# First expert stage of a macaron transformer layer: weighted rows added at their destination in place of gathered running sums

## The diff under test

In the first stage alone, VectorE writes the weighted result without adding anything to it, and GpSimd scatters it with an addition at the destination; the gather of sums and its semaphore go. Before VectorE overwrites `sums`, it now waits for the scatter of the tile before. The target gets 128 spare rows behind its 4096, and a pad in partition p names spare row p, so no index is out of bounds and pads are transferred too. The spare rows are filled by one more copy in routing. The second stage is as before.

```diff
-            self.x1 = dram("after_first_moe", (N, D))
+            self.x1_slots = dram("after_first_moe", (N + P, D))
+            self.x1 = self.x1_slots[0:N, :]
...
-            self.moe("m1", self.x1, self.routing)
+            self.moe("m1", self.x1_slots, self.routing)
...
+                sp.dma_start(self.x1_slots[N:, :], x_flat[0:P, :]).then_inc(x_copied, 16)
...
-                sp.wait_ge(x_copied, 16)
+                sp.wait_ge(x_copied, 32)
...
+                nc.gpsimd.iota(spare_i[:], pattern=[[0, 1]], base=N + 1, channel_multiplier=1).then_inc(iotas, 1)
...
-                link(nc.vector.tensor_scalar(empty[:], found, 0.0, float(NOWHERE), ALU.is_equal, ALU.mult))
+                link(nc.vector.tensor_scalar(empty[:], found, 0.0, spare[:], ALU.is_equal, ALU.mult))
...
+            adds = routing is not None
...
+                def add_rows(n):
+
+                    if not (isinstance(n, int) and n == 0):
+                        pool.wait_ge(stored, n * 16)
+                    nc.gpsimd.tensor_copy(sums_at[:], self.slot_rows[:, bass.ds(n, 1), :].rearrange("p o k -> p (o k)")
+                                          ).then_inc(sums_at_set, 1)
+                    pool.wait_ge(sums_at_set, n + 1)
+                    self.hold(pool, added, n + 1)
+                    nc.gpsimd.indirect_dma_start(
+                        target, bass.IndirectOffsetOnAxis(ap=sums_at[:, 1:2], axis=0), sums[:], None,
+                        compute_op=ALU.add).then_inc(stored, 16)
...
                         if ahead:
                             gather(At(t.n + 3, None, 1 - t.par))
-                        scatter(t.n - 1)
-                        load_sums(t)
...
+                        if adds:
+                            add_rows(t.n - 1)
+                        else:
+                            scatter(t.n - 1)
+                            load_sums(t)
...
-                load_sums(At.const(0))
+                if not adds:
+                    load_sums(At.const(0))
...
+                if adds:
+                    self.hold(pool, stored, used * 16)
...
                 def accumulate(n):
+                    if adds:
+                        if not (isinstance(n, int) and n == 0):
+                            dve.wait_ge(stored, n * 16)
+                        dve.wait_ge(down_done, n + 1)
+                        nc.vector.tensor_scalar(sums[:], ps_o[:], self.slot_w[:, bass.ds(n, 1)], None,
+                                                ALU.mult).then_inc(added, 1)
+                        return
                     dve.wait_ge(sums_in, n * 16 + 16)
```

More of the change, by code:

```diff
@@ L42 @@
 GONE = 64
-NOWHERE = 8192
 SWITCH_AT = 32
@@ L209, in routing @@
             iota_ri = sb("iota_ri", [P, P], I32)
+            spare_i = sb("spare_i", [P, 1], I32)
+            spare = sb("spare", [P, 1])
             iota_ti = sb("iota_ti", [P, TILES], I32)
@@ L372, in link @@
                     dve.wait_ge(step, iv[0])
-                dve.wait_ge(iotas, 4)
-                for f, i in ((iota_e, iota_ei), (iota_r, iota_ri), (iota_t, iota_ti)):
+                dve.wait_ge(iotas, 5)
+                for f, i in ((iota_e, iota_ei), (iota_r, iota_ri), (iota_t, iota_ti), (spare, spare_i)):
                     link(nc.vector.tensor_copy(f[:], i[:]))
@@ L763, in body @@
                             gather(At(t.n + 3, None, 1 - t.par))
-                        scatter(t.n - 1)
-                        load_sums(t)
-                    when(pool, used > t.n, body, lambda: when(pool, used > t.n - 1, lambda: scatter(t.n - 1)))
+                        if adds:
[3 more added lines that the diff above has]
+                            load_sums(t)
+                    finish = add_rows if adds else scatter
+                    when(pool, used > t.n, body, lambda: when(pool, used > t.n - 1, lambda: finish(t.n - 1)))
                 gather(At.const(0), True)
                 gather(At.const(1), True)
-                load_sums(At.const(0))
+                if not adds:
+                    load_sums(At.const(0))
                 gather(At.const(2))
@@ L777, in _ @@
                 step(At.const(TILES - 1), False)
-                when(pool, used > TILES - 1, lambda: scatter(TILES - 1))
+                when(pool, used > TILES - 1, lambda: (add_rows if adds else scatter)(TILES - 1))
+                if adds:
+                    self.hold(pool, stored, used * 16)
             @block.tensor
```

## What the kernel has to compute

```python
def _L0_ffn_ref(hidden_states, gate_weight, up_weight, down_weight, topk_idx, topk_weight):
    flat_expert = topk_idx.reshape(-1)
    flat_weight = topk_weight.reshape(-1)
    perm = jnp.argsort(flat_expert)
    tok_sorted = jnp.repeat(jnp.arange(n), top_k)[perm]
    xs = x[tok_sorted]
    g = jax.lax.ragged_dot(xs, jnp.swapaxes(gate_weight, 1, 2), group_sizes)
    u = jax.lax.ragged_dot(xs, jnp.swapaxes(up_weight, 1, 2), group_sizes)
    o = jax.lax.ragged_dot(_silu(g) * u, jnp.swapaxes(down_weight, 1, 2), group_sizes)
    o = o * flat_weight[perm][:, None]
    return jnp.zeros((n, h), dtype=x.dtype).at[tok_sorted].add(o)
...
x = x + 0.5 * _L0_ffn_ref(_layernorm(x), ...)
x = x + _L0_attn_ref(_layernorm(x), wq, wk, wv, wo, inv_freq)
x = x + 0.5 * _L0_ffn_ref(_layernorm(x), ...)
```

## Where the time went without the edit

| | before |
|---|---|
| median time, us | 7307.21 |
| profiled execution, us | 7309.61 |
| its span, us | 7307.9 |
| TensorE busy, share of the span | 93% |
| VectorE, ScalarE, GpSimd busy | 58%, 32%, 25% |
| queue q1 (loads and stores issued by SyncE): MB, share of 16 DMA engines' span | 663.04, 36.9% |
| queue q0 (GpSimd's indirect transfers): MB, share | 408.00, 18.5% |

### Profiler output for the unedited kernel

The page is one execution under the profiler, slowest core; times in us unless marked ns, Lnnn a source line. Parts: engine busy times, 40 slices in busy tenths (PEclk is TensorE's granted clock), DMA queues, the critical chain, the costliest instruction groups (busy, mean ns, idle before and its releaser), DMA issues. The chain is left out here.

```text
span 7307.9 us, 118786 instructions
## 1 busy us (share of the span) xinstructions
PE 6804.5 (93%) x32880; PEld 5419.1 (74%) x32881; DVE 4245.4 (58%) x5789; ACT 2310.5 (32%) x3591; POOL 1856.2 (25%) x2164
## 2 busy tenths in 40 slices
PE   4799999999999996999997999997999999999998
PEld 2677777777777775888886777775888888888886
DVE  8665565556556555666664333435656565656554
ACT  6222222222222223555554222222322222322222
POOL 0333333333333330000000000003343433343433
PEclk9899999999999998999998999998999999999999
DMA  8877777777878852111112222227666666666664
GB/s 294 188 185 187 189 187 190 185 176 184 198 181 195 191 156 78 46 49 46 46 43 94 110 104 103 103 95 183 179 169 182 172 178 168 170 180 181 178 179 128
DMA packets 608793, 1105.31 MB, mean 151 GB/s; under 512 B 45538, under 2 KB 447458, under 8 KB 596192
## 3 DMA queue, kind: packets, MB, share of 16 engines
q1 hardware_dynamic: 462432, 663.04, 36.9%
q0 software_dynamic: 127872, 408.00, 18.5%
q10 hardware_dynamic: 18432, 33.56, 1.2%
HBM read 825.51 MB, written 306.18 MB: 155 GB/s over the span
## 5 line engine op out<-in xcount | busy, mean ns | idle before, releaser
L739 POOL DMA_INDIRECT m_xg<-normalized_rows,m_x_at x1080 | 1136.7, 1053 | 474.5 <-issue 246.2
L77 PE MATMUL m_ps_g<-m_w_hi,m_x_hi 128*128 128x512 f32 x2112 | 881.9, 418 | 94.4 <-DVE m_x_lo L957 80.6
L78 PE MATMUL m_ps_g<-m_w_lo,m_x_hi 128*128 128x512 f32 x2112 | 856.5, 406 | 0.0
L77 PE MATMUL m_ps_o<-m_w_hi,m_m_hi 128*128 128x512 f32 x2112 | 839.9, 398 | 16.9 <-DVE m_m_lo L987 11.5
L79 PE MATMUL m_ps_g<-m_w_hi,m_x_lo 128*128 128x512 f32 x2112 | 853.1, 404 | 0.0
L963 DVE SCALAR_TENSOR_TENSOR m_sums<-m_ps_o,slot_weight,m_sums 128x1024 f32<-128x1024 f32 x264 | 336.2, 1274 | 883.6 <-DMA m_sums<-after_first_moe,m_sums_at 495.9
L79 PE MATMUL m_ps_o<-m_w_hi,m_m_lo 128*128 128x512 f32 x2112 | 839.3, 397 | 0.0
L78 PE MATMUL m_ps_o<-m_w_lo,m_m_hi 128*128 128x512 f32 x2112 | 838.6, 397 | 0.0
L79 PE MATMUL m_ps_u<-m_w_hi,m_x_lo 128*128 128x512 f32 x2112 | 837.5, 397 | 0.0
L77 PE MATMUL m_ps_u<-m_w_hi,m_x_hi 128*128 128x512 f32 x2112 | 837.0, 396 | 0.0
L78 PE MATMUL m_ps_u<-m_w_lo,m_x_hi 128*128 128x512 f32 x2112 | 836.8, 396 | 0.0
(11 more groups left out here) (264 smaller groups left out, 12163.8 us busy)
## 6 DMA issues: line engine op xcount, KB each, us to landing
m_nat_gate_down<-n_L_ffn_gate_weight_dram SPq DMA_DIRECT2D x264, 512.0 KB, 11.6
m_nat_up<-in_L_ffn_up_weight_dram SPq DMA_DIRECT2D x264, 512.0 KB, 14.5
m_nat_gate_down<-n_L_ffn_down_weight_dram SPq DMA_DIRECT2D x128, 512.0 KB, 13.9
turned_down_weights<-m_turned_gate_down SPq DMA_DIRECT2D x32, 2048.0 KB, 20.3
m_turned_gate_down<-turned_down_weights SPq DMA_DIRECT2D x32, 2048.0 KB, 8.6
attention_weights<-s_prob_t ACTq DMA_DIRECT2D x128, 256.0 KB, 2.4
v_prob_t<-attention_weights SPq DMA_DIRECT2D x32, 1024.0 KB, 5.8
m_xg<-normalized_rows,m_x_at POOLq DMA_INDIRECT x1080
```

Of the source, the lines that this page charges most:

```text
L77: nc.tensor.matmul(out, x_hi, w_hi, start=start, stop=False)
L78: nc.tensor.matmul(out, x_hi, w_lo, start=False, stop=False)
L739: nc.gpsimd.indirect_dma_start(xg[:, t.par, b * 256:(b + 1) * 256], None, self.xn.rearrange("n (a h) -> (n a) h", a=4), bass.IndirectOffse ...
```

## A guess before measuring

TensorE was taken to set the pace in the first expert stage. 18 us from earlier store landings, a few us less idle elsewhere and a little more at the stage's end made 19 us less: 7288 us, between 7225 and 7350.

## Measured

The changed kernel took 7097.29 us (median of 4 runs, 7095.32 to 7100.01), the kernel before 7306.3 us beside it (7303.32 to 7309.35).

What follows compares the result with a forecast made beforehand.

Steps and rivals of the forecast that it cites:

- I count it as almost nothing: TensorE has no wait for the addition.: First expert stage: removing VectorE's 469 us wait before the addition for the gathered sums was taken to gain almost nothing.
- What holds VectorE up there is the store of the turned down weights.: Behind TensorE's 122 us wait for `m_mid`: VectorE's 146 us store wait; landing 0.6 us earlier for 30 experts, 18 us.
- At most some 130 us of idle time, and a little of the clock: First expert stage: the most to be had from TensorE, busy 2166 of 2300 us at a granted clock of 0.97.
- A fourth of the engines' time for the sums is saved.: DMA engines, first stage: gathered sums are 63 MB or 15%; the add takes most back, pads travel, a fourth saved.
- The new wait for the previous scatter costs nothing.: VectorE before overwriting `sums`: no cost, at a landing near 3.4 us in tiles of about 19 us.
- The other side: Adding transfer dearer than gather and scatter together; store lands 3 us later for 30 experts: about 7397 us; slower, chance 0.28.

## Afterwards

### Why the prediction was wrong

**The main cause.** The 209 us come mainly from a wait of VectorE that the prediction dismissed: the one for the gathered sums. With that wait alone put back into a kernel with the adding scatter, behind a gather of only 64 B per slot, the time rose from 7118.81 to 7250.23 us (131 us); with a gather of 3584 B per slot it rose from 7171.67 to 7355.25 us (184 us). The rest of the account, each step one pair of runs: from the kernel before (7305 us) to the adding scatter with gather and wait, +50 us; without the wait, -184 us; the gather cut from 3584 to 64 B per slot, -53 us; that gather gone, and GpSimd free to issue the next x gathers before the scatter has landed, -22 us. That ends at 7097 us. The steps are not independent: the bytes are worth 53 us without the wait and 105 us with it. And the wait was priced beside an adding scatter, which lands later than the plain one of the kernel before (6.5 against 3.4 us). With a plain scatter only the sum is measured: without gather and wait the kernel takes 7082.65 us, 224 us less than before; the addition then costs 15 us. That the wait is the largest part of these 224 us too is likely, but no run shows it.

**"I count it as almost nothing: TensorE has no wait for the addition."** This, said of the 469 us in which VectorE waited for the sums, is the step that failed. The rows were read rightly, but they name only the last link. The timelines show VectorE, ScalarE and GpSimd taking their instructions in the order of the program, so a wait is also a wait for all that stands behind it. Behind the addition stood the turning of the next x tile (at 1468.01 us of the trace before, after 9.47 us of waiting), behind that ScalarE's cast and silu (1470.22 us), behind those the split of the new gate weights and the turning of the down weights, and behind these the store of the turned down weights, to which the waits of TensorE for the middle values (122 us in 35 pieces) led back. VectorE could make good what it had lost only slowly: scatter, landing, gather, landing and addition form a loop. Against TensorE's 17.3 us for a tile, its turn took 27.8 us at the median while the store and the weight loads were in flight, 17.1 us in the turn after, and 12.4 us in the turn after that. At the median the addition began 4.1 us after the last down matmul had ended; after the change it is 0.2 us, and in 63 tiles between 300 and 2500 us VectorE is there first and waits for TensorE, up to 5.1 us. The chain down to the silu and the store is read from the traces; the runs show the worth of the wait as a whole, not of each link. With the wait and all traffic left in place and only the addition moved behind the turning of x, the kernel gained no more than 23 us (7281.47 us): the silu came early, but the low part of x then waited in its place, and TensorE waited for the addition itself (25.7 us in 17 pieces).

**"What holds VectorE up there is the store of the turned down weights."** True as a last link, and this wait did go (from 146 us to 8.5 us), but by the medians about half of it because the store was issued 2.8 us earlier against TensorE, which the prediction had not thought of. The other half is a landing 2.9 us sooner, where the prediction had 0.6 us. The landing does not hang on the bytes alone: with the addition moved and all gathered bytes in place it took 18.4 us, against 20.4 us before and 17.5 us after.

**"At most some 130 us of idle time, and a little of the clock."** The bound was mis-sized. The idle time that went is 141 us over the stage, near the bound, but the matmuls themselves became shorter, from 235 to 228 ns, as the granted clock went from 0.97 to 1.00, and that gave some 73 us more. It was at hand in the rows of the second stage, where 9825 matmuls took 2239 us, 228 ns each, at 1.00. The time of a matmul went with the idle time of TensorE in all runs. Between 300 and 2500 us the kernel with the large gather awaited was idle for 149 us at 237 ns a matmul, the kernel before for 129 us at 235 ns, the one with the addition moved for 116 us and the one with the small gather awaited for 97 us, both at 234 ns, the one with the large gather not awaited for 52 us at 231 ns, with the small one not awaited for 20 us at 229 ns, and the changed kernel for 5 us at 228 ns.

**"A fourth of the engines' time for the sums is saved."** This term did not hold either. Adding took 1.5 us of the engines' time for each tile more than a plain scatter; the gather of seven eighths of a row raised the share of GpSimd's queue from 28.4% to 35.6% of 2200 us, 1.3 us for each tile. So an add costs about what the gather had cost, and the engines' load for each tile is nearly the same: 0.79 x 19.0 us is 15.0 us before, 0.84 x 17.3 us is 14.5 us after. Nonetheless the bytes had a price in time (53 us).

**"The new wait for the previous scatter costs nothing."** Right in the changed kernel, though the landing takes 6.5 us and not 3.4 us: no wait for it stands among VectorE's, as from the addition to the landing of its scatter it never took more than 14.8 us, and TensorE needs 17.3 us for a tile.

**The other side**, an adding transfer that makes the kernel slower, had its first half: it is dearer than the plain one, but not than gather and scatter together, and it costs 15 us of time in the changed kernel.

### What to carry to other kernels

A wait on an engine that is not the bottleneck costs nothing only if all that stands behind it in that engine's order can come as late; follow the instructions after the wait to the bottleneck before writing it off. Where a read-modify-write through DRAM runs once for each tile, set the length of its loop beside the bottleneck's time for a tile, and take the worst turns and not the median alone: here the median was 13.2 us against TensorE's 17.3 us, but the turn with the weights in flight took 27.8 us. An addition at the destination, which takes the read out of the loop, was worth far more here than the bytes (131 to 184 us for the wait, 53 us for the bytes where nothing waits). And where the bottleneck is TensorE with gaps, compare the time of one matmul with that of a stretch without gaps: closing the gaps gave back 7 of 235 ns here.

### What the runs showed of the hardware

An indirect scatter of 128 rows of 4 KB that adds at its destination lands in 6.5 us, a plain one in 3.4 us (medians of the stage; the fastest 6.0 and 3.3 us), and GpSimd is busy issuing it for 1.62 against 0.99 us. GpSimd's queue, which carries it beside the x gathers, takes 28.8% of the DMA engines' time in the stretch against 20.0%. The Trainium skill, in "DMA: Bandwidth & Descriptors", section "SDMA does more than copy", says that each DMA engine has small compute units inline with its data stream, among them one that adds two streams element by element. With this the trace agrees in that no compute engine's busy time holds the addition: VectorE's one instruction for each tile takes 1283 ns with it and without it, and nothing else was added to an engine but GpSimd's longer issue. The Trainium skill, in "DMA: Bandwidth & Descriptors", section "Rules for kernel authors", says that an accumulating DMA reads its destination and writes it later with nothing holding the bytes in between, and asks for a wait on the earlier DMA's semaphore. The changed kernel does wait so between tiles. GpSimd stands there for 130 us in 30 pieces, with no wait for the scatter among VectorE's or TensorE's, and no run here tries it without.

The byte counts of the profile do not show the read of the destination: the page of the changed kernel and that of its twin with the plain scatter both have

```profile
HBM read 756.83 MB, written 306.71 MB: 150 GB/s over the span
```

so a transfer that adds is seen in the engines' share and in the landing, not in the bytes.
